# Rotary attention: the softmax division moved to the context, the rotated parts added on GpSimd, and another split of the PSUM banks with another order

**Profile.** How to read it: one execution, slowest core, us unless ns; L and a number is a source line. 1 busy time by engine, 2 the same in 40 slices (tenths; PEclk the granted TensorE clock), 3 DMA queues, 4 the chain that set the end, 5 groups by cost and what they waited for, 6 DMA issues and landing times.

```text
span 1608.1 us, 27568 instructions
## 1 busy us (share of the span) xinstructions
PE 1369.8 (85%) x10138; PEld 1033.3 (64%) x10138; DVE 987.3 (61%) x2360; ACT 728.2 (45%) x1872; POOL 627.6 (39%) x848
## 2 busy tenths in 40 slices
PE   5998998899989976788988889888889888899853
PEld 4776868687776863565756556656556656567542
DVE  2636455363646544887786786777687777776523
ACT  3333242423324213566465555655565564655511
POOL 1212132022304203655465465464555555454310
PEclk8999999999999995899999999999999999999985
DMA  5410000000000002111121111112111211111000
GB/s 179 77 52 14 1 1 1 1 1 1 1 1 1 1 1 61 45 46 35 27 53 40 25 43 41 34 46 54 27 33 47 52 35 34 40 35 33 14 0 14
DMA packets 42550, 50.25 MB, mean 31 GB/s; under 512 B 11761, under 2 KB 23857, under 8 KB 42033
## 3 DMA queue, kind: packets, MB, share of 16 engines
q1 hardware_dynamic: 40800, 47.17, 12.0%
q10 hardware_dynamic: 1616, 1.32, 0.3%
HBM read 10.70 MB, written 4.19 MB: 9 GB/s over the span
## 4 chain that ended last, share of the span: by engine, by line
PE 26%; DVE 16%; POOL 13%; issue 3%; ACT 3%; SPq 1%; DMA 0%; POOLq 0%; DVEq 0%; PEldq 0%; ACTq 0%
POOL r_prob L1685 11%; PE bank L1571 7%; PE bank L1554 5%; DVE r_ntop L1726 4%; PE bank L1535 4%; PE bank L1592 4%; PE bank L1518 2%; DVE r_probT L1745 2%; DVE r_probT L1747 2%; PE bank L1514 2%; DVE r_by_cos L1717 2%; ACT r_prob L1628 2%; DVE rows L224 1%; POOL r_crossed L1667 1%; SPq L1793 1%
## 5 line engine op out<-in xcount | busy, mean ns | idle before, releaser
L1628 ACT ACTIVATE r_prob<-bank,r_ntop 128x512 f32<-128x512 f32 (+3 forms) x512 | 264.0, 524 | 313.4 <-DVE r_ntop L1726 313.3
L1685 POOL TENSOR_SCALAR r_prob<-r_prob,r_inv 128x128 f32<-128x128 f32 (+3 forms) x512 | 287.5, 582 | 286.4 <-DVE r_inv L1736 286.1
L1726 DVE TENSOR_REDUCE r_ntop<-bank 128x1 f32<-128x512 f32 (+3 forms) x512 | 220.9, 483 | 126.3 <-PE bank L1540 124.8
L1535 PE MATMUL bank<-r_kT,r_qT 64*128 64x256 f32 (+1 forms) x1536 | 209.6, 384 | 74.3 <-ACT r_prob L1628 73.7
L1554 PE MATMUL bank<-ident,r_prob 128*128 128x128 f32 x1280 | 195.7, 287 | 48.0 <-POOL r_prob L1685 38.5
L1535 PEld LDWEIGHTS bank<-r_kT,r_qT 64*128 64x128 f32 x1536 | 141.5, 193 | 137.4 <-issue 134.7
L1667 POOL TENSOR_TENSOR r_crossed<-r_crossed,rope_sb 128x512 f32<-128x512 f32 x128 | 175.0, 1380 | 116.6 <-DMA r_crossed<-r_straight 116.6
L1554 PEld LDWEIGHTS bank<-ident,r_prob 128*128 128x128 f32 x1280 | 138.8, 143 | 81.4 <-POOL r_prob L1685 49.8
L1236 POOL TENSOR_TENSOR prob<-prob,inv 128x392 f32<-128x392 f32 x64 | 54.4, 849 | 346.1 <-DVE inv L1311 346.1
L1571 PE MATMUL bank<-r_probT,r_vals 128*64 128x512 f32 (+3 forms) x1024 | 154.2, 444 | 0.8 <-issue 0.8
L1319 DVE COPY z<-bank 128x512 f32<-128x512 f32 x128 | 81.4, 678 | 100.3 <-PE bank L1000 100.3
(11 more groups left out here) (239 smaller groups left out, 2322.9 us busy)
## 6 DMA issues: line engine op xcount, KB each, us to landing
r_crossed<-r_straight SPq DMA_DIRECT2D x512, 64.0 KB, 2.0
out_dram<-x SPq DMA_DIRECT2D x8, 256.0 KB, 2.7
wqkv_sb<-in_L_attn_a_w_qkv_dram SPq DMA_DIRECT2D x1, 1536.0 KB, 7.9
wide<-in_L_attn_b_wqkv_dram SPq DMA_DIRECT2D x3, 512.0 KB, 3.5
unmixed<-cmat SPq DMA_DIRECT2D x8, 128.0 KB, 3.1
wide<-unmixed SPq DMA_DIRECT2D x1, 1024.0 KB, 4.7
mixed<-wide SPq DMA_DIRECT2D x1, 1024.0 KB, 4.5
cmat<-mixed SPq DMA_DIRECT2D x8, 128.0 KB, 5.8
```

The lines of the kernel that those rows point to most:

```text
L1535: nc.tensor.matmul(dst[e][:, at + lo:at + hi], qT[rows[e], p, t * P:(t + 1) * P], kT[rows[e], p, lo:hi], start=(lo == 0), stop=False, skip ...
L1628: ins = nc.scalar.activation(prob[:, p % 2, e, OFF[t]:OFF[t] + w], SB[sring.slot((p, n, e))][:, at:at + w], ACT.Exp, bias=ntop[:, p % 2, e ...
L1685: ins = nc.gpsimd.tensor_scalar(row, row, inv[:, p % 2, e, t:t + 1], 1.0, ALU.mult, ALU.mult)
L1726: ins = nc.vector.tensor_reduce(ntop[:, p % 2, e, t:t + 1], SB[sring.slot((p, n, e))][:, at:at + w], AX_X, ALU.max, negate=True)
```

**Old kernel.**

| what | value |
|---|---|
| time, median of 3 (lowest to highest) | 1606.57 us (1605.19 to 1607.58) |
| the profiled execution, its span | 1609.84 us, 1608.1 us |
| busy in the whole span: PE, DVE, ACT, POOL | 85%, 61%, 45%, 39% |
| busy in 750 to 1500 us: PE, DVE, ACT, POOL | 653.4, 548.1, 425.7, 401.5 us |
| probability transposes in 750 to 1500 us (20 in a step) | 1052 |
| granted TensorE clock in five windows of 150 us there | 0.98 to 1.00 |
| mean of a row maximum (L1726), an exponential (L1628), its sum's read-out (L1628) | 483, 524, 200 ns |
| mean of the sine product on GpSimd (L1667), the cosine product on VectorE (L1717) | 1381, 928 ns |
| mean of the context's copy out of PSUM (L1644) | 603 ns |
| POOL r_prob L1685 in the chain that ended last | 11% of the span |

**Task.**

```python
def _L0_attn_b_ref(x, wqkv, wo):
    b, s, _ = x.shape
    qkv = jnp.einsum('bsh,hf->bsf', x, wqkv).reshape(b, s, 3, H, D)
    q, k, v = (qkv[:, :, 0], qkv[:, :, 1], qkv[:, :, 2])
    pos = jnp.broadcast_to(jnp.arange(s, dtype=jnp.float32)[None, :], (b, s))
    q = rope_alternate(q, pos)   # [first * cos - second * sin, second * cos + first * sin]
    k = rope_alternate(k, pos)
    q = q / jnp.sqrt(jnp.float32(D)).astype(q.dtype)
    logits = jnp.einsum('bqhd,bkhd->bhqk', q, k)
    causal = jnp.where(jnp.tril(jnp.ones((s, s), dtype=bool))[None, None], 0.0, NEG_INF).astype(logits.dtype)
    probs = jax.nn.softmax(logits + causal, axis=-1)
    ctx = jnp.einsum('bhqk,bkhd->bqhd', probs, v).reshape(b, s, H * D)
    return jnp.einsum('bsf,fh->bsh', ctx, wo)
...
x = x + _L0_attn_b_ref(_layernorm(x, axis=-1), L0_attn_b_wqkv, L0_attn_b_wo)
```

**Modification.** The probabilities stay undivided. GpSimd spreads each pair's reciprocals to a [128, 512] tile; TensorE transposes it in four blocks (a new place r, one step later, that takes a slot of the probT ring); ScalarE copies that to the context's tile; and VectorE multiplies the context in PSUM by it where ScalarE only copied it. The sum of the rotated parts goes from VectorE to GpSimd. The scores have two PSUM banks in place of three and the projections two in place of one. ScalarE copies out t2 and t3 in place of t0 and t2. The first transposes wait for the exponentials of s2, no longer for GpSimd. The order of a step is another.

```diff
             prob = sb("r_prob", [P, 2, 2, TRI])
+            inv_wide = sb("r_inv_wide", [P, 2, N])
...
-            T_ON_ACT = [True, False, True, False, False]
+            T_ON_ACT = [False, False, True, True, False]
+            SHARE = len(TBANK)
...
-            STEP = ["x", "s0", "f0", "q0", "s1", "t0", "t1", "q1", "v", "t2", "f1", "q2", "s2", "t3", "t4"]
+            STEP = ["x", "s0", "f0", "t0", "r", "q0", "s1", "t1", "t2", "f1", "v", "s2", "q1", "t3", "t4", "q2"]
...
-            sring = Ring(sem, "rope_scores", 3, [(p, n, e) for p in range(HP) for n in range(NS) for e in range(2)])
-            pring = Ring(sem, "rope_probT", 2, [(p, n) for p in range(HP) for n in range(5)])
-            qring = Ring(sem, "rope_proj", 1, [(b, *key) for b in range(B) for key in
+            sring = Ring(sem, "rope_scores", 2, [(p, n, e) for p in range(HP) for n in range(NS) for e in range(2)])
+            pring = Ring(sem, "rope_probT", 2, PKEYS)
+            qring = Ring(sem, "rope_proj", 2, [(b, *key) for b in range(B) for key in
...
-            SB, QB, PB, CB = [bank[i] for i in (0,1,6,)], [bank[i] for i in (2,)], bank[4:6], bank[7:8]
+            SB, QB, PB, CB = [[bank[i] for i in at] for at in ((0,1,), (2,6,), (4,5,), (7,))]
...
                     def prob_transpose(b, p, n):
-                        if n in (0, 1):
-                            pe.wait_ge(s_prob, b * H + (2 * p + n + 1))
-                        pring.wait_empty(pe, (p, n), b)
+                        key = (b * HP + p, n)
+                        if n < 2:
+                            sring.wait_freed(pe, (p, NS - 1, n), b)
+                        if n == SHARE:
+                            pe.wait_ge(s_wide, b * HP + p + 1)
+                        pring.wait_empty(pe, key, 0)
+                        if n == SHARE:
+                            for t in range(TILES):
+                                ins = nc.tensor.transpose(PB[pring.slot(key)][:, t * P:(t + 1) * P],
+                                                          inv_wide[:, p % 2, t * P:(t + 1) * P], ident[:, :])
+                            pring.fill(ins, key)
+                            return
...
                     def keep_probT(b, p, n):
-                        if T_ON_ACT[n]:
-                            pring.wait_full(act, (p, n), b)
+                        key = (b * HP + p, n)
+                        if n == SHARE:
+                            pring.wait_full(act, key, 0)
+                            pring.free(nc.scalar.activation(ctxT[:, p, :], PB[pring.slot(key)][:, :], ACT.Copy), key)
...
-                    def keep_ctx(b, p):
-                        cring.wait_full(act, p, b)
-                        cring.free(nc.scalar.activation(ctxT[:, p, :], CB[0][:, :], ACT.Copy), p)
...
+                    def rotate(b, u, n):
+                        k = n - ADD_LAG
+                        if 0 <= k < NQK:
+                            g = item(b, u, k)
+                            w, i = PROJ[k]
+                            pool.wait_ge(s_cos, g + 1)
+                            pool.wait_ge(s_sin, g + 1)
+                            nc.gpsimd.tensor_tensor((qT if w == "q" else kT)[:, u * HQ + i, :], by_cos[:, g % Y, :],
                                                     crossed[:, g % C, :], ALU.add).then_inc(s_rot, 1)
...
                         if p < HP:
-                            for e in range(2):
-                                alone(pool, s_inv, b * H + (2 * p + e + 1))
-                                for t in range(TILES):
-                                    row = prob[:, p % 2, e, OFF[t]:OFF[t] + (t + 1) * P]
-                                    ins = nc.gpsimd.tensor_scalar(row, row, inv[:, p % 2, e, t:t + 1], 1.0, ALU.mult, ALU.mult)
-                                ins.then_inc(s_prob, 1)
...
+                            pool.wait_ge(s_inv, b * H + 2 * p + 2)
+                            if b * HP + p >= 2:
+                                pring.wait_full(pool, (b * HP + p - 2, SHARE), 0)
+                            nc.gpsimd.tensor_scalar(inv_wide[:, p % 2, :].rearrange("p (t e d) -> p t e d", t=TILES, e=2),
+                                                    inv[:, p % 2, :, :].rearrange("p e t -> p t e").unsqueeze(3)
+                                                    .broadcast_to([P, TILES, 2, DH]), 1.0, 1.0, ALU.mult, ALU.mult)                                .then_inc(s_wide, 1)
...
+                    def share_ctx(b, p):
+                        cring.wait_full(dve, p, b)
+                        pring.wait_freed(dve, (b * HP + p, SHARE), 0)
+                        cring.free(nc.vector.tensor_tensor(ctxT[:, p, :], CB[0][:, :], ctxT[:, p, :], ALU.mult), p)
```

More of the change, by code:

```diff
@@ L1408, in hybrid_block @@
             BESIDE = len(PROJ) // HQ
-            STEP = ["x", "s0", "f0", "q0", "s1", "t0", "t1", "q1", "v", "t2", "f1", "q2", "s2", "t3", "t4"]
+            STEP = ["x", "s0", "f0", "t0", "r", "q0", "s1", "t1", "t2", "f1", "v", "s2", "q1", "t3", "t4", "q2"]
             COS_LAG, SIN_LAG, ADD_LAG = 1, 2, 3
             CROSSINGS = P // half
-            sring = Ring(sem, "rope_scores", 3, [(p, n, e) for p in range(HP) for n in range(NS) for e in range(2)])
-            pring = Ring(sem, "rope_probT", 2, [(p, n) for p in range(HP) for n in range(5)])
-            qring = Ring(sem, "rope_proj", 1, [(b, *key) for b in range(B) for key in
+            PKEYS = [(g - 1, int(place[1:])) if place[0] == "t" else (g - 2, SHARE) for g in range(B * HP + 2)
+                     for place in STEP if place[0] == "t" and 0 < g <= B * HP or place == "r" and g >= 2]
+            sring = Ring(sem, "rope_scores", 2, [(p, n, e) for p in range(HP) for n in range(NS) for e in range(2)])
+            pring = Ring(sem, "rope_probT", 2, PKEYS)
+            qring = Ring(sem, "rope_proj", 2, [(b, *key) for b in range(B) for key in
                                                [("x",)] + [("q", u, n) for u in range(2) for n in range(len(PROJ))]])
             cring = Ring(sem, "rope_ctx", 1, list(range(HP)) + ["out"])
-            SB, QB, PB, CB = [bank[i] for i in (0,1,6,)], [bank[i] for i in (2,)], bank[4:6], bank[7:8]
+            SB, QB, PB, CB = [[bank[i] for i in at] for at in ((0,1,), (2,6,), (4,5,), (7,))]
             norm = rope_norm
@@ L1428, in hybrid_block @@
             s_high2 = sem("rope_xT_high")
-            s_prob = sem("rope_prob")
+            s_wide = sem("rope_inv_wide")
             def item(b, u, k):
@@ L1484, in in_turn @@
                         turn(*last, n)
+                    elif what == "r" and second:
+                        turn(*second, SHARE)
                     elif what == "x" and unit and p == HQ:
@@ L1553, in prob_transpose @@
                             for t in range(k, TILES):
-                                ins = nc.tensor.transpose(PB[pring.slot((p, n))][:, at:at + P],
+                                ins = nc.tensor.transpose(PB[pring.slot(key)][:, at:at + P],
                                                           prob[:, p % 2, e, OFF[t] + k * P:OFF[t] + (k + 1) * P],
@@ L1557, in prob_transpose @@
                                 at += P
-                        pring.fill(ins, (p, n))
+                        pring.fill(ins, key)
                     def values(b, p):
@@ L1564, in values @@
                         for n in (3, 4):
-                            pring.wait_freed(pe, (p, n), b)
+                            pring.wait_freed(pe, (b * HP + p, n), 0)
                         cring.wait_empty(pe, p, b)
@@ L1635, in keep_probT @@
                     def keep_probT(b, p, n):
-                        if T_ON_ACT[n]:
-                            pring.wait_full(act, (p, n), b)
-                            e, k = TBANK[n][0]
-                            pring.free(nc.scalar.activation(probT[:, p % 2, e, OFFT[k]:OFFT[k] + 512],
-                                                            PB[pring.slot((p, n))][:, :], ACT.Copy), (p, n))
-                    def keep_ctx(b, p):
-                        cring.wait_full(act, p, b)
-                        cring.free(nc.scalar.activation(ctxT[:, p, :], CB[0][:, :], ACT.Copy), p)
+                        key = (b * HP + p, n)
+                        if n == SHARE:
+                            pring.wait_full(act, key, 0)
+                            pring.free(nc.scalar.activation(ctxT[:, p, :], PB[pring.slot(key)][:, :], ACT.Copy), key)
+                        elif T_ON_ACT[n]:
+                            pring.wait_full(act, key, 0)
+                            e, k = TBANK[n][0]
+                            if n < 4:
+                                ins = nc.scalar.activation(probT[:, p % 2, e, OFFT[k]:OFFT[k] + 512],
+                                                           PB[pring.slot(key)][:, :], ACT.Copy)
+                            else:
+                                ins = nc.scalar.activation(probT[:, p % 2, :, OFFT[k]:OFFT[k] + 256],
```

(34 more changed lines are left out.)

**Estimate beforehand.** TensorE was taken to bound the rotary stage: 0.9 us won less 0.6 us paid a step, 19 us over 64 steps, plus 6 us at the first projections and the drain, gave 1582 us, range 1553 to 1615 us.

**Effect.** Faster: a run takes 3.3% less time than it did.

| kernel | median us (lowest to highest) | profiled span |
|---|---|---|
| before, with the runs made beside the changed kernel | 1607.07 (1605.19 to 1610.30) | 1608.1 |
| changed | 1554.27 (1549.53 to 1559.92) | 1547.7 |

The ratio is 0.967, with a 95% interval of 0.963 to 0.971: the change saves 52.8 us by the medians.

A forecast was written before the change was run, and what follows sets the result against it.

The forecast's parts named there:

- TensorE bounds the stage: Rotary stage: between 750 and 1500 us TensorE is busy for 653.4 us; a step lasts 14.3 us, with 12.4 us of matmuls.
- idle time was put at 1.8 us a step before and about 0.9 us after: TensorE in the rotary steps: less waiting for exponentials and GpSimd's division wins 0.9 us a step.
- s1 would have to wait for both exponentials of s0: Scores with two banks: 2.5 us until both exponentials are through, 1.9 us of it filled by other work, 0.6 us open.
- The 0.3 us a step put down for s2 and s0: TensorE's waits at the other two score groups, which have more work ahead of them: 0.3 us a step.
- TensorE itself gets four transposes more in each of 64 steps, 0.59 us, 38 us in all: TensorE's added transposes in the rotary steps: a cost of 0.59 us a step, 38 us in all, set against the gain.
- 19 us: The rotary steps' net gain: 0.9 us won less 0.6 us paid, 0.3 us a step, 19 us over 64 steps.
- The relief of VectorE: VectorE in each step: loses two sums of 0.9 us, gains one product of about 0.7 us, so maxima come earlier.
- The adverse case: VectorE reaches the maxima late, half a microsecond more in each step: about 1613 us; chance of slower overall 0.22.
- 6 us were given for the first projections and the drain: First twelve projections, with two banks for one, and the drain, without a division of some 4 us: another 6 us gained.

**Why the gain was twice what was forecast.**

The forecast was 1582 us, 25 us below the 1606.57 us of the kernel before; 1554.3 us was measured, 52.3 us below it. The direction was right and the time lies just inside the range of 1553 to 1615 us, at its lower edge; the size was half of the real one. "48 steps" are the same 48 of the 64 steps in each trace, 685.7 us before and 646.5 us after.

**Main cause.** Two things, of about equal worth. First, TensorE's first transposes no longer wait for GpSimd's division, a wait that the whole run before has with 38.5 us:

```profile
PE bank L1554 <- POOL r_prob L1685: 38.5, 38, 3.3
```

With only the division and the sum moved, and banks, order and the split of the copies between ScalarE and VectorE as before, the kernel takes 0.982 of the time before. Second, on top of that, the new order together with the new banks brings it to 0.967. Neither works alone: with the division moved, the new order with the old banks gives 0.976 and the new banks with the old order 1.009. And banks and order without the moved division give 1.007. The split of the copies always went with the order and was not tried by itself.

**What held.** TensorE bounds the stage, and its idle time was put at 1.8 us a step before and about 0.9 us after. In 48 steps it was 90.5/48 = 1.9 and 51.3/48 = 1.1 us. That s1 would have to wait for both exponentials of s0 behind a score ring of two, with 0.6 us left open, was also right: apart from six long ones, 32 steps have this wait, with 0.54 us on the mean, and the other ten have none above 0.15 us. That the sum of the idle time came out so near is in part luck. The 0.3 us a step put down for s2 and s0 were 1.6 us in all 48 steps, 0.03 us a step; and 31.3 us, 0.65 us a step, were six waits of over 1 us ahead of s1, which the forecast's sum did not have (before: 17.0 us in six such waits, and 12.2 us in eight ahead of s0).

**The step that failed: "TensorE itself gets four transposes more in each of 64 steps, 0.59 us, 38 us in all", paid in full on top of the idle time.** In 48 steps TensorE's busy time went from 595.1 to 595.3 us, so the whole term of 0.6 us a step was not there. So the steps fell by 47.8 us from the first scores to the last, where the forecast had 19 us. Three things are in that.
- The price was too high. 0.59 us is the piece of the chain from the end of the group before to the end of the transposes; but matmuls overlap, and four more in a run cost less. With the four transposes made twice, busy time rose by 19.4 us in 48 steps, 0.40 us for each four, which would be 26 us over 64 steps and not 38.
- They stand where TensorE waits. In a step without work of the slot network it took 3.57 us from s0 to s1 with four and with eight of them, since VectorE's maximum and ScalarE's two exponentials set that time; the medians of the 48 steps are 3.58 and 3.70 us. Of the 19.4 us that the doubled ones added, the steps grew by 3.8 us only.
- The new order with the new banks gives busy time back. With the division moved in the old order TensorE was busy for 610.5 us; in the new order with the new banks for 595.3 us, with the same instructions. A group of four transposes counts for 0.36 us when a projection follows at once, and for 0.54 to 0.60 us when scores or a wait follow: the tail of the last matmul is hidden only if the next group can start. In the old order the four transposes of the reciprocals stood right ahead of s1, and took 27.9 us of 48 steps, counted to the start of what follows or to their own end, whichever came first; in the new order 17.1 us. (Even in the old order busy time rose by 15.3 us only, since the projections and the other transposes, counted the same way, took 6.4 and 5.5 us less than before.) In a forecast, where the new group stands is part of its price.

**VectorE.** The relief of VectorE, given as a reason for earlier maxima, is not what brought the gain: with the sum back on VectorE the ratio is 0.969 (0.965 to 0.972) against 0.967 (0.963 to 0.971), though VectorE then has 55 us more to do in 48 steps. The adverse case, VectorE late with the maxima in each step, did not come in each step. It came in three of the 48, one in each 16, in which VectorE first normalizes the input of the next batch and then takes the maxima of s0. The step of the kernel before, then the same one of the changed kernel (start, duration):

```profile
899.74 1.60 DVE L224 TENSOR_SCALAR r_xn<-x,moments,rstd 128x128 f32<-128x128 f32 x4 [2.15 <-POOL rstd L210]
...
902.89 1.19 PE L1535 MATMUL bank<-r_kT,r_qT 64*128 64x256 f32 x8 [4.12 <-ACT r_prob L1628]
...
879.36 3.45 DVE L224 TENSOR_SCALAR r_xn<-x,moments,rstd 128x128 f32<-128x128 f32 x4 [3.61 <-POOL rstd L210]
...
885.04 1.23 PE L1542 MATMUL bank<-r_kT,r_qT 64*128 64x256 f32 x4 [9.18 <-ACT r_prob L1644]
```

VectorE waits for a factor that GpSimd computes, now behind the rotated parts in GpSimd's stream, 3.61 us for 2.15, and then takes 3.45 us for 1.60. TensorE waits 9.2 us for 4.1. Three such waits are 27.6 of the 51.3 us that TensorE is still idle in 48 steps. With the sum back on VectorE they are 6.4 us each; but the other waits of over 1 us then grow from 3.7 to 16.2 us, so nothing is won.

**The ends.** 6 us were given for the first projections and the drain. It was 4.7 and 5.0 us in the two profiled executions, 9.7 us: right in kind, too small by 4 us. The other kernels show both causes. The stretch to the first scores took 25.4 to 27.0 us in every kernel with two projection banks and 30.8 to 31.7 us with one; the stretch from the last pair's first scores to the end took 83.2 to 84.9 us wherever the division was moved and 88.9 to 89.2 us where it was not.

What stays open: the old and the new order differ in many places at once, and the runs do not say which move within the new order carries most of its part. The division and the sum were not separated in the old order. And nothing was tried against the waits that are left, the three of 9.2 us and the 0.54 us of the plain steps.

**What to carry to other kernels.**

Before pricing work added to the bounding engine, find where in its order it will stand: in front of a wait that another engine sets, it fills the wait, as four transposes of 0.40 us did here, which made 48 steps longer by 3.8 us and not by 19.4. The price of one matmul more is how far it pushes the next group back and not its duration in the profile. Look also at the longest single waits and not only at the sum: three of them were over half of what was left. And buffers and order are one choice: the same split of PSUM banks was worth -0.9% in one order (0.976 to 0.967) and +2.7% in the other (0.982 to 1.009), in percent of the time before, so neither should be judged, or thrown away, by itself.

**What the runs showed of the hardware.**

Four float32 transposes of 128x128 are listed with a mean duration of 273 ns each and 0.60 us for the four, but doubling them cost 19.4 us of busy time for 192, 101 ns each. The Trainium skill, TensorE: Matmul & The Clock Gate, section Back-to-back issue gap, gives a sustained spacing of about 81 ns for matmuls of 128 columns, set by weight load and matmul together; the trace's 101 ns is of that kind and a quarter above it.

The same sum of two 128x512 float32 tiles takes a median of 682 ns on VectorE (sum put back) and 1275 to 1278 ns on GpSimd, 1.87 times as long. The Trainium skill, GPSIMD Engine Reference, section 3.1 Elementwise — side-by-side cycle accounting, has 1.96 for 2048 elements, and the trace agrees within 5%.

VectorE's cosine product of two SBUF tiles has a median of 683 ns and a maximum of 1774 ns in the changed kernel; its mean between 750 and 1500 us is 921 ns there, and 816 ns with the sum back on VectorE, where GpSimd has less to do. The long ones all look like this:

```profile
873.78 1.26 POOL L1696 TENSOR_TENSOR r_crossed<-r_crossed,rope_sb 128x512 f32<-128x512 f32 x1
...
873.93 1.67 DVE L1738 TENSOR_TENSOR r_by_cos<-r_straight,rope_sb 128x512 f32<-128x512 f32 x1 [0.92 <-POOL r_qT L1690]
```

Of the 128 cosine products of the changed kernel, 53 started with more than 0.2 us left of a GpSimd product or sum of 128x512, and every one of them ended 0.54 to 0.55 us after that GpSimd instruction did. 46 of the 128 took over 1 us; with the sum back on VectorE it is 16 of 128. So the sum on GpSimd made some of what stayed on VectorE longer: the 101 cosine products between 750 and 1500 us were busy for 93.0 us with it there and for 82.4 us without. The Trainium skill, SBUF — State Buffer, section SBUF: two separate sides, says that VectorE's operations with two SBUF inputs and GpSimd's that read SBUF take a shared pair of ports in turn, the later one waiting for the other's whole instruction; the trace agrees, with the 0.54 to 0.55 us behind the other's end. Not every GpSimd instruction that reads SBUF did it: the seven products that started beside one of 128x8 or 128x4 took 0.68 us.
